# Interleaving a front's drain with the next stage's first turn, and spreading four tiles' attention over later turns

## The edit

Steps 20 to 25 of the front no longer run by themselves. The front runs 20 full steps; what is left of tiles 10 to 15 is written into the queues of PE, ACT and DVE among the pieces of the routed stage's first turn (0, 0), in hand-written orders, and in one of its own for POOL. The masked attention of tile 12 starts at the end of that mix; tiles 12 to 15 are cut into pieces ("qk", "as", "p", "pt", "att", "ou", "add2", "apply2", "l2") that are set between the pieces of turns (1, 0), (0, 1), (1, 1) and (2, 0). The exponential of such a tile goes between the Exp and Ln of the turn's softplus. The masked attention gets a third set of small buffers for these tiles. The constant rows of the later layers and the shared weights are built in steps 3, 4 and 9 of the front in place of after it, and the arrays of the layer-2 attention are cleared and built during the turns.

```diff
-        FRONT_LAST = 10
+        FULL_STEPS = TILES + 4
+        LATE = TILES - C1 // P
-        pe_parts.append(lambda e: run_steps(e, TILES, FRONT_LAST, lambda s: front_pe(e, s)))
...
+        def front_pe_run(pe):
+            for step in range(FULL_STEPS):
+                for kind, n in front_step(FRONT_PE, step):
+                    front_pe(pe, kind, n)
+                if step == PRODUCTS:
+                    products(pe)
+                    rows_pe(pe)
...
+        PE_MIX = [front("qk", 11), front("h", 12), front("as", 11), of_first("R"), front("out", 15), of_first("H", 0), front("lnt", 13),
+                  front("fo", 12), of_first("H", 1), front("pt", 11), of_first("L"), of_first("H", 2), front("att", 11), front("h", 13),
+                  of_first("H", 3), front("l1", 12), front("ou", 11), of_first("H", "s"), front("l2", 10), front("lnt", 14), ("R", 1, 0, None),
+                  front("fo", 13), of_first("O"), front("h", 14), of_first("M", "A0"), of_first("M", "B0"), front("l1", 13),
+                  of_first("M", "A1"), of_first("M", "B1"), front("lnt", 15), of_first("M", "A2"), front("l2", 11), of_first("M", "B2"),
+                  ("L", 1, 0, None), of_first("M", "AB"), front("fo", 14), front("h", 15), of_first("B", BETA), front("l1", 14),
+                  of_first("X", BETA), front("qk", 12), of_first("W"), front("fo", 15), front("as", 12), of_first("B", GATE),
+                  of_first("X", GATE), front("l1", 15)]
+        DVE_MIX = [front("add2", 10), front("as", 11), front("silu", 12), front("add0", 15), front("apply2", 10), front("p", 11),
+                   front("add1", 12), front("again", 14), front("apply0", 15), front("apply1", 12), of_first("L"), front("again apply", 14),
+                   front("att", 11), of_first("K"), front("silu", 13), front("again", 15), front("add2", 11), front("add1", 13),
+                   front("again apply", 15), front("apply2", 11), of_first("M", "A0"), front("apply1", 13), of_first("M", "B0"),
+                   of_first("M", "A1"), front("silu", 14), of_first("M", "B1"), of_first("M", "A2"), front("add1", 14), of_first("M", "B2"),
+                   of_first("M", "AB"), ("L", 1, 0, None), front("apply1", 14), of_first("err"), front("silu", 15), ("K", 1, 0, None),
+                   of_first("clamp"), front("as", 12), front("add1", 15), of_first("S"), front("apply1", 15), of_first("U"), front("p", 12),
+                   of_first("E")]
...
+        LATE_TILES = {(1, 0): 13, (0, 1): 14, (1, 1): 15, (2, 0): 16}
...
+            old = n - 1
+            of_old = next((x[1:3] for x in order if x[0] == "F"), (0, 0))
+            at = {"pe": [(("H", 1), "pt", old), (("M", "B0"), "att", old), (("M", "A2"), "ou", old), (("F", *of_old, None) if new[0] == 2 else ("B", BETA), "l2", old),
+                         (("X", BETA), "qk", n), (("G", *of_old, None) if new[1] == 0 else ("B", GATE), "as", n)],
+                  "act": [(("H", 1), "pt", old), (("F", *of_old, None), "l2", old), (("C", BETA), "qk", n)],
+                  "dve": [(("M", "B0"), "att", old), (("M", "A2"), "add2", old), (("M", "AB"), "apply2", old), (("clamp", None), "as", n),
+                          (("U", None), "p", n)]}[engine]
...
-        pe_order = until([x for turn in turns() for x in pe_turn(*turn)], PE_END)
...
+        pe_order = whole(pe_turn, PE_MIX, PE_END, "pe")
+        act_order = whole(act_turn, ACT_MIX, ACT_END, "act")
+        dve_order = whole(dve_turn, DVE_MIX, DVE_END, "dve")
```

More of the change, by code:

```diff
@@ L87, in plan_jobs @@
     def plan_jobs(self, jobs):
-        fills = Fills({})
-        for job, n, k in jobs:
+        for fills, job, n, k in jobs:
             fills.banks.setdefault(job, {})[n] = k
@@ L357, in build @@
         sp_parts.append(sp_load_w1f)
-        setup_plan = banks.plan_jobs([(f"A{c}", 0, c) for c in range(4)])
+        setup_plan = Fills()
+        banks.plan_jobs([(setup_plan, f"A{c}", 0, c) for c in range(4)])
         consts_ready = sem("consts_ready")
@@ L638, in build, with front_step @@
+        FULL_STEPS = TILES + 4
+        LATE = TILES - C1 // P
         PRODUCTS = 3
+        def front_step(order, step):
+            return [(kind, step - lag) for kind, lag in order if 0 <= step - lag < TILES]
         def front_jobs(step):
[L642 to L645 removed]
+            jobs = [(a0, job, n, FRONT_BANKS[job]) for kind, n in front_step(FRONT_PE, step) for job in FRONT_OUT.get(kind, (kind,))]
+            return jobs + ([(a0, f"B{c}", 0, 4 + c) for c in range(4)] + [(a0, "crow", 0, 0)] if step == PRODUCTS else [])
@@ L646, in build, with a1_slot @@
+        def a1_slot(t):
+            return t.n % 2 if t.n < LATE else 2
+        a0 = Fills()
+        banks.plan_jobs([job for step in range(FULL_STEPS) for job in front_jobs(step)])
         tail_a0 = Tail(a0, ["y", f0hb[:, :]], double=True, affine="f0", ready=sem("a0_lnT_ready"))
@@ L665, in build @@
         f0_silu = sem("f0_silu")
-        v1, e1, p1, pT1, y1 = (v.rearrange("p (u k) -> p u k", u=2) for v in over(f1_lb[:, :, :, :].rearrange("p n s t -> p (n s t)"), [2 * P] * 5))
-        qk1 = f1_lb[:, 1, 0:1, :].rearrange("p s (u w k) -> p (s u) w k", u=2, w=2)
-        sm1 = sb("sm1", [P, 2, 3])
+        v1, e1, p1, pT1, y1, qk1 = (list(x) for x in zip(*(
+            over(where, [P] * 5 + [2 * P]) for where in (f1_lb[:, 0, :, :].rearrange("p s t -> p (s t)"), f1_lb[:, 1, :, :].rearrange("p s t -> p (s t)"),
+                                                         ctx_tok[:, C1 + C1 // P * 96:]))))
+        sm1 = sb("sm1", [P, 3, 3])
         a1_max, a1_rsum, a1_probs = (sem(f"a1_{x}") for x in ("max", "rsum", "probs"))
@@ L823, in front_pe, with exps, front_act @@
                 stored(pe, a0, "pt", t)
-                nc.tensor.matmul(ps(k, P), v1[:, u, :], pT1[:, u, :], start=True, stop=True).then_inc(full[k], 1)
-            t = step - 8
-            if t.valid(TILES):
+                nc.tensor.matmul(ps(k, P), v1[u], pT1[u], start=True, stop=True).then_inc(full[k], 1)
+            if kind == "l1":
                 tail_f0.turn(pe, t)
-            t = step - 4
-            if t.valid(TILES):
+            if kind == "turn1":
                 turn_probs(pe, t, 1)
-            t = step - 3
-            if t.valid(TILES):
+            if kind == "q3":
                 queries(pe, t, 3)
-            t = step - 10
-            if t.valid(TILES):
+            if kind == "l2":
                 tail_a1.turn(pe, t)
-            t = step - 4
-            if t.valid(TILES):
+            if kind == "u1":
                 weigh_keys(pe, t, 1)
-            t = step - 9
-            if t.valid(TILES):
-                u, k = t.n % 2, a0.bank("ou", t)
+            if kind == "ou":
+                u, k = a1_slot(t), a0.bank("ou", t)
                 fill(pe, a0, "ou", t)
                 stored(pe, a0, "att", t)
[L845 to L851, removed]
+                nc.tensor.matmul(ps(k, D), y1[u], wgt(1, "o"), start=True, stop=True).then_inc(full[k], 1)
+        def exps(act, t, b):
+            for half in range(2):
+                filled(act, a0, f"s{b}{'ab'[half]}", t)
+            act.wait_ge(a0_max, t.times(2, b + 1))
+            for half in range(2):
+                k = a0.bank(f"s{b}{'ab'[half]}", t)
+                for j in range(4):
+                    g = 4 * half + j
+                    m = nc.scalar.activation(e0[:, b, g, :], ps(k, P, j * P), ACT.Exp, bias=negmax0[:, b, g:g + 1],
+                                             accum_out=sum0[:, b, g:g + 1])
+                m.then_inc(free[k], 1)
+        def front_act(act, kind, n_tile):
+            t = At(n_tile)
+            if kind == "h":
                 k = a0.bank("h", t)
@@ L862, in front_act @@
                 m.then_inc(free[k], 1)
[L863 to L865 removed]
+            if kind == "qk":
+                u, k = a1_slot(t), a0.bank("qk", t)
                 if t.n == 0:
@@ L868, in front_act @@
                 filled(act, a0, "qk", t)
[L869 to L890, removed]
@@ L891, in front_act @@
-            t = step - 9
-            if t.valid(TILES):
-                u, k = t.n % 2, a0.bank("pt", t)
+                nc.scalar.activation(qk1[u][:, 0:P], ps(k, P), ACT.Identity, bias=bqs[:, 0:1], scale=D ** -0.5)
+                nc.scalar.activation(qk1[u][:, P:2 * P], ps(k, P, P), ACT.Identity, bias=vec("a1_bk")).then_inc(free[k], 1)
+            if kind == "exp0":
+                exps(act, t, 0)
+            if kind == "e1":
+                u, k = a1_slot(t), a0.bank("s", t)
+                filled(act, a0, "s", t)
+                act.wait_ge(a1_max, t.times(1, 1))
+                nc.scalar.activation(e1[u], ps(k, P), ACT.Exp, bias=sm1[:, u, 0:1], accum_out=sm1[:, u, 1:2]) \
+                    .then_inc(free[k], 1)
@@ L894, in front_act @@
+            if kind == "exp1":
+                exps(act, t, 1)
+            if kind == "pt":
+                u, k = a1_slot(t), a0.bank("pt", t)
                 filled(act, a0, "pt", t)
```

(179 more changed lines are left out.)

227 lines of the change are left out of this document (96 added, 131 removed).

## The program it belongs to

```python
# layer 0: attention of x over [x, ctx], 16 heads of 64; then LayerNorm, quantised SiLU feed-forward, 128-512-128
x = x + attend0(layer_norm(x), concat(layer_norm(ctx), layer_norm(x)))
x = x + silu(ln(x) @ dequant(fc1) + b1) @ dequant(fc2) + b2
# layer 1 attention: one head of 128, each sequence over its own ctx (masked in a tile of two sequences)
x = x + softmax(mask(q(ln(x)) @ k(ctx).T * 128 ** -0.5)) @ v(ctx) @ Wo
# layer 1 feed-forward, "routed": two iterations; top 2 of 8 experts, a shared expert, gates
for _ in range(2):
    ctrl = weighted top-2 experts([x, v]) + shared([x, v])     # 3 x 128 columns: alpha, beta, gate
    v = sigmoid(alpha) * v - softplus(beta) * (x - mu)
    x = x + 0.1 * sigmoid(gate) * v                            # then a gated GELU correction
# layers 2 and 3 follow
```

## Where the time went without the edit

| | |
|---|---|
| median of 3 runs | 980.78 us (980.16 to 980.88) |
| the profiled execution's own time | 980.44 us |
| its span in the profile | 978.6 us |
| PE busy | 880.7 us (90%) |
| DVE busy | 643.4 us (66%) |
| ACT busy | 543.8 us (56%) |
| POOL busy | 296.6 us (30%) |
| chain that ended last, by engine | PE 59%, DVE 19%, POOL 10%, issue 7%, ACT 4% |

### Its profile

One profiled execution on the slowest core, in us unless ns is written; L12 is line 12 of the kernel. 1 busy time (PEld: TensorE's weight loads), 2 busy tenths in 40 slices (PEclk: granted clock), 3 DMA queues, 4 the chain that ended last, 5 costly groups with the idle time before them and its releaser, 6 DMA issues.

```text
span 978.6 us, 18232 instructions
## 1 busy us (share of the span) xinstructions
PE 880.7 (90%) x6190; PEld 599.7 (61%) x6190; DVE 643.4 (66%) x1645; ACT 543.8 (56%) x1532; POOL 296.6 (30%) x604
## 2 busy tenths in 40 slices
PE   6898999999999866889999989999999576799886
PEld 6787898889998755433444434444677345477642
DVE  4667677767766443576567567558998556478666
ACT  3564676767767732265526445454677364467525
POOL 3253355544554331000000000021464205333228
PEclk9999999999999975899999999999999689699978
DMA  9500000000000000000000000000000000000001
GB/s 348 92 1 2 1 2 1 2 1 1 2 1 2 1 1 0 1 0 1 0 1 0 1 1 0 1 1 1 24 2 2 1 0 2 1 2 3 2 2 43
DMA packets 7815, 13.44 MB, mean 14 GB/s; under 512 B 4342, under 2 KB 5036, under 8 KB 7468
## 3 DMA queue, kind: packets, MB, share of 16 engines
q1 hardware_dynamic: 7724, 12.27, 4.0%
HBM read 11.22 MB, written 1.05 MB: 13 GB/s over the span
## 4 chain that ended last, share of the span: by engine, by line
PE 59%; DVE 19%; POOL 10%; issue 7%; ACT 4%; DMA 1%; DVEq 0%; SPq 0%; POOLq 0%; ACTq 0%
PE psum L1401 8%; PE psum L712 6%; POOL rstd L494 4%; PE psum L748 4%; PE psum L695 3%; PE psum L704 2%; PE psum L1762 2%; POOL arena L1099 2%; PE psum L1747 2%; DVE negmax L965 2%; PE psum L779 2%; PE psum L1420 2%; PE psum L1385 2%; PE psum L1410 2%; PE psum L724 2%
## 5 line engine op out<-in xcount | busy, mean ns | idle before, releaser
L491 POOL TENSOR_TENSOR ve<-mv,epsv 128x1 f32<-128x1 f32 x176 | 35.5, 202 | 535.3 <-DVE mv L486 535.3
L1401 PE MATMUL psum<-arena,w1f 128*128 128x512 f32 x240 | 109.5, 592 | 0.0
L881 ACT ACTIVATE arena<-psum,negmax 128x128 f32<-128x128 f32 x256 | 90.6, 408 | 24.8 <-DVE negmax L965 24.8
L494 POOL TENSOR_TENSOR rstd<-ve,epsv 128x1 f32<-128x1 f32 x176 | 97.3, 553 | 13.7
L1401 PEld LDWEIGHTS psum<-arena,w1f 128*128 128x128 f32 x240 | 45.5, 190 | 50.0 <-issue 48.4
L500 DVE TENSOR_SCALAR yln<-x_tok,mv,rstd 128x128 f32<-128x128 f32 x128 | 53.7, 426 | 22.0 <-POOL rstd L494 21.0
L695 PE MATMUL psum<-arena,sclA 128*128 128x128 f32 x512 | 64.5, 281 | 1.0 <-ACT arena L914 1.0
L1099 POOL TENSOR_TENSOR arena<-arena,rsum 128x512 f32<-128x512 f32 x64 | 65.2, 1040 | 0.0
L965 DVE TENSOR_REDUCE negmax<-psum 128x8 f32<-128x1024 f32 x32 | 39.1, 1225 | 38.9 <-PE psum L748 38.9
L712 PE MATMUL psum<-arena 128*128 128x512 f32 x128 | 63.5, 616 | 0.5 <-ACT arena L933 0.2
L881 ACT ACTIVATION_READ_ACCUMULATOR arena<-psum,negmax 128x1 f32 x256 | 63.4, 248 | 0.0
(11 more groups left out here) (315 smaller groups left out, 2058.3 us busy)
## 6 DMA issues: line engine op xcount, KB each, us to landing
w<-in_w0qk SPq DMA_DIRECT2D x2, 512.0 KB, 4.9
w<-in_w0vo SPq DMA_DIRECT2D x1, 1024.0 KB, 7.5
cT<-in_cT SPq DMA_DIRECT2D x1, 1024.0 KB, 14.8
out<-x_tok SPq DMA_DIRECT2D x4, 256.0 KB, 2.0
rows<-in_rows SPq DMA_DIRECT2D x1, 836.0 KB, 12.2
x_tok<-in_x_tok SPq DMA_DIRECT2D x1, 768.0 KB, 9.6
ctx_tok<-in_ctx_tok SPq DMA_DIRECT2D x1, 768.0 KB, 10.9
wa<-in_wa SPq DMA_DIRECT2D x1, 768.0 KB, 17.7
```

The lines of the kernel that those rows point to most:

```text
L494: pool.tensor_tensor(rstd[:, u, self.i:self.i + 1], ve[:, u, self.i:self.i + 1], epsv[:, 1:2], ALU.pow) \
L881: m = nc.scalar.activation(e0[:, b, g, :], ps(k, P, j * P), ACT.Exp, bias=negmax0[:, b, g:g + 1], accum_out=sum0[:, b, g:g + 1])
L1401: nc.tensor.matmul(ps(k), w1("e2", j * 384 + arg * D, j * 384 + (arg + 1) * D), f1_Hm[:, n, 2 * j + i, :], start=False, stop=False)
```

## Forecast, written ahead of the run

The prediction took the drain as bound by each tile's chain of small steps, with PE possibly bounding the mix. 25 us won in the mix less 3 us in four turns gave 958 us, 8 times in 10 between 943 and 971 us.

## Timing with the edit

Change in run time: -3.1%.

The changed kernel takes 948.66 us (median of 4 runs, 946.31 to 952.42) against 980.47 us for the kernel before (973.09 to 980.88): a ratio of 0.9691, 95% interval 0.9658 to 0.9724, so some 31 us faster. The profiled execution took 947.61 us, its span 945.8 us.

The account below looks back on a forecast made before the run.

Parts of the forecast that it names:

- What bounds the drain: Drain, 337.6 to 395.5 us: each tile's chain of small steps bounds it, not throughput or transfers; PE busy 37.3 of 57.9 us.
- the stops that the prediction named: Drain: PE waits for ScalarE's copies and VectorE's probabilities, in three and four stops, 4.7 and 6.7 us.
- The mix: Drain and first turn run together: 61 us in place of 86.3 us, 25 us less.
- the 52 us of work: PE work in the mix: about 25 us of drain at full clock, an estimate, plus the turn's 27.4 us.
- 22 us for the whole: Net gain of the whole kernel: 25 us won in the mix less 3 us lost in the four turns.
- the allowance for stops: In the mix: 9 us, because in-order queues let a late piece of a tile hold up the turn behind it.
- Where the gain would come from: Drain and first turn, one after the other before, now run together, 25 us less.
- The price in the four turns: Masked attention of tiles 12 to 15: same work cost there, plus waits of about 0.7 us a turn, 3 us in all.
- The way to slower: Tile round trips stay 11.3 us, turn's DVE products wait behind, nothing overlaps, 3 us stops per turn: 993 us; slower, chance 0.09.

## Afterwards

### Why the prediction was right on the side, and where its sum missed

The kernel went from 980.5 to 948.7 us. The main cause is that the drain's waits are filled, in two ways: by a new order of the drain's own pieces, two tiles at a time instead of by steps, and by weaving them into the first turn. Take the stretch from the end of the front's 20 full steps to the first correction product of turn (2, 0). It took 236.4 us in the kernel before and 205.8 us in the changed kernel. With the drain set ahead of the turn again it took 232.0 us in step order and 218.95 us in the new order. So the new order won 13.05 us and the weave on top of it 13.2 us. By whole times (976.7 and 967.2 us, and 950.3 for the changed kernel beside the latter) the two are 9.5 and 16.9 us, so together they are worth some 26 us, and which is the larger is not shown. No run wove the drain in step order, so what the weave would win without the new order stays open. The spreading of the four late tiles' attention, by itself and with the set-up that moved along, is worth 4.4 us of that stretch: the kernel with its drain unwoven and in step order took 976.7 us where the kernel before took 979.4, a difference that its interval does not tell from none.

- **What bounds the drain (a chain of small steps at a low clock): right.** Before, PE was busy 37 of 58 us at a clock of 0.66. But the stops that the prediction named, at the masked attention's pieces, hid others. With the four tiles' attention left out of the old kernel, the drain still took 47.3 us at 0.65, with three stops of 3.1 us for the SiLU and five for the LayerNorms, 9.2 us in each group.
- **The mix, said to take 61 us: it took 47.4.** This is the term that was mis-sized. It held 9 us of stops, and PE was idle only 3.5 us (47.39 - 43.87). It also kept the late tiles' PE work in the mix, while 6.4 us of it had moved on; without that the 52 us of work are 45.6, and 43.9 were measured. The prediction had 22 us for the whole, and the stretch gave 30.65; 5.5 of the 8.7 us between them are the allowance for stops. It was too large: the three stops left are 1.9, 1.2 and 0.4 us. The likely reason, read from the orders, is that nearly every piece that has to wait has work of the other stage, or of the next tile, set ahead of it in the queue.
- **Where the gain would come from (drain and turn running together): only a part of it.** The prediction took the drain's chain as given and looked only to the turn to fill it. With the drain ahead of the turn, nothing woven, the new order ran it in 29.7 us, the old order in 42.5: the drain's tiles are independent of each other and could fill each other's waits all along.
- **The price in the four turns (PE work the same, and 3 us of waits): right.** Leaving the late attention out of the changed kernel shortened the turns by 9.8 us, 6.4 us of PE work and 3.5 us of stops, and the stretch ahead of them, where tile 12 begins, by 4.1 us. The whole time fell by 12.8 us. Left out of the old kernel it freed 10.9 us of the drain, and 15.9 us of the whole time: the attention cost about the same in either place. But once the drain's other waits are filled it matters where it goes: in a block of its own it took 26.9 us at a clock of 0.65, and the kernel 960.8 us in place of 950.3.
- **The way to slower (nothing overlaps, 3 us of new stops in each of the turns) did not come about:** drain and first turn took 47.4 us together in place of 86.6, and 3.5 us of stops came in all four turns together.
- **Not in the sum:** the front ends 1.5 us later, and up to 5 us later in other profiles of the same front. The constant rows' products, moved into step 3, are behind a wait of 0.63 us in the profile after and of 2.42 us in its repeat, and the bank they use gives another 0.64 us; before, they cost about 0.9 us between drain and turn. In the three profiles where that wait was 0.3 to 0.8 us the front ended at 338.8 to 339.6 us, in the three where it was 2.2 to 2.4 us at 341.9 to 342.6 us, against 337.4 us before. That this is the reason is argued from the traces; no run put the rows back.

The Trainium skill, in "Perfetto Trace Analysis", section "Optimization Strategy", says that where a kernel's most-contended engine changes from regime to regime, interleaving the regimes may help in addition to work within each. Here TensorE was the busiest engine in both, 37.3 of 57.9 us in the drain and 27.4 of 28.4 us in the turn, and the two differed in how full it was; the trace agrees on the two ways to gain, with 13.2 us from interleaving and 13.05 us from work within the drain.

### What to carry to other kernels

When a pipeline drains, look first for an order of the tiles that are left in which one tile's round trip through the other engines lies under another tile's products: here that took the drain from 42.5 to 29.7 us with no help from the next stage. A weave with the next stage came on top of that, and only a run with the new order and no weave told the two apart. Set in pieces among work that filled TensorE already, a short dependent chain cost half as much again as its own work (9.8 us for 6.4, in the four turns that took most of it); in a block of its own it took 26.9 us. Before allowing for stops in a woven queue, look at what stands between each piece and the one that it waits for; where independent work fills that gap, the allowance can be small (3.5 us here, where 9 were allowed).

### What the runs showed of the hardware

In this drain waits cost twice, by themselves and by the clock. With the drain in step order, ahead of the turn, TensorE's granted clock was 1.00 (the 2.4 GHz level) at 350 to 355 us; after a stop of 3.09 us it fell, to a mean of 0.72 in the next 5 us and to 0.50, the 1.2 GHz level, from 360 us on. The eight matmuls of either feed-forward product took 1.06 us before that stop and 1.9 to 2.05 us from 360 us on (L744 is the first product, L783 the second):

```profile
352.80 1.06 PE L744 MATMUL psum<-lnT,f0w 128*128 128x128 f32 x8
356.94 1.83 PE L783 MATMUL psum<-f0w,arena 128*128 128x128 f32 x8 [3.09 <-DVE arena L974]
...
367.17 2.05 PE L783 MATMUL psum<-f0w,arena 128*128 128x128 f32 x8 [3.08 <-DVE arena L974]
...
350.00:355.00 5.00, 2.76 (x21) 2.20 (x19) 2.96 (x11) 2.18 (x9) 2.71 (x7) 1.00 0.01 2
355.00:360.00 5.00, 2.05 (x9) 1.68 (x9) 1.27 (x3) 1.53 (x6) 0.14 (x1) 0.72 0.00 0
360.00:365.00 5.00, 2.37 (x10) 2.10 (x10) 1.64 (x6) 1.36 (x6) 2.82 (x7) 0.50 0.00 2
365.00:370.00 5.00, 2.26 (x9) 1.89 (x9) 1.28 (x3) 1.76 (x7) 0.00 (x0) 0.50 0.00 0
```

So a part of each gain above goes with the clock: over the drain it was 0.67 in step order, 0.86 in the new order, and 0.93 in the mix. From the end of the 20 full steps to the first correction product of turn (2, 0), TensorE's busy time for the same work was 205.9 us before, 199.6 with the attention spread, 195.6 with the new order as well and 191.0 woven. That is 15.0 of the 30.65 us won there, an estimate of the clock's part; the rest is idle time. No run changed the clock alone. The Trainium skill, "TensorE: Matmul & The Clock Gate", section "HAM oscillation — how this bites in real kernels", tells of short work between waits that runs at the low clock again and again; this trace agrees, with 2.05 us for products that take 1.06 us.
